# A decoder that reads its context less the last key, scores in eight array blocks, and normalises the probabilities on GpSimd

**Profiler page.** How to read it: one execution, slowest core, us unless ns; L and a number is a source line. 1 busy time by engine, 2 the same in 40 slices (tenths; PEclk the granted TensorE clock), 3 DMA queues, 4 the chain that set the end, 5 groups by cost and what they waited for, 6 DMA issues and landing times. The chain is left out here.

```text
span 4348.1 us, 100504 instructions
## 1 busy us (share of the span) xinstructions
PE 3857.8 (89%) x41564; PEld 2896.4 (67%) x41564; DVE 2601.9 (60%) x5431; ACT 1840.4 (42%) x5087; POOL 309.6 (7%) x560
## 2 busy tenths in 40 slices
PE   7986995999999999999999998659678879888866
PEld 6765984677777777777777776548545569555535
DVE  3435113777777777777777775641157757446635
ACT  2221321444555455455445444212166736346522
POOL 0000101000000000000000000020111100000000
PEclk9997997999999999999999999969899979999977
DMA  4111484001101101101111100127654410000001
GB/s 155 61 63 41 150 298 166 31 31 53 50 31 53 50 31 53 50 31 53 50 33 50 50 31 11 48 83 288 215 166 147 154 47 1 26 30 30 11 2 49
DMA packets 135347, 323.03 MB, mean 74 GB/s; under 512 B 35496, under 2 KB 94056, under 8 KB 110448
## 3 DMA queue, kind: packets, MB, share of 16 engines
q1 hardware_dynamic: 131824, 308.22, 21.2%
q0 software_dynamic: 3072, 8.39, 0.5%
HBM read 289.01 MB, written 14.94 MB: 70 GB/s over the span
## 5 line engine op out<-in xcount | busy, mean ns | idle before, releaser
L2580 ACT COPY layers_pT<-banks 128x512 f32<-128x512 f32 x384 | 227.7, 593 | 551.3 <-PE banks L2348 550.6
L2272 PE MATMUL banks<-ctx_tiles,weights_a 128*128 128x512 f32 x768 | 363.7, 596 | 0.0
L2279 PE MATMUL banks<-weights_a,ctx_tiles 128*128 128x256 f32 x1536 | 363.1, 379 | 0.0
L2573 ACT ACTIVATE layers_probs<-banks,layers_negmax 128x256 f32<-128x256 f32 x768 | 354.9, 481 | 13.7 <-DVE layers_negmax L2438 6.8
L2279 PEld LDWEIGHTS banks<-weights_a,ctx_tiles 128*128 128x128 f32 x1536 | 284.7, 190 | 76.1 <-issue 46.4
L2416 DVE TENSOR_TENSOR layers_V<-banks,rows_a 128x512 f32<-128x512 f32 x192 | 132.8, 692 | 220.5 <-PE banks L2279 216.6
L2348 PE MATMUL banks<-const,layers_probs 128*128 128x128 f32 x1536 | 244.0, 281 | 2.8 <-ACT layers_pT L2580 2.8
L2348 PEld LDWEIGHTS banks<-const,layers_probs 128*128 128x128 f32 x1536 | 171.1, 141 | 106.2 <-issue 96.2
L2437 DVE TENSOR_REDUCE layers_negmax<-banks 128x4 f32<-128x1024 f32 x192 | 233.8, 1218 | 3.0 <-PE banks L2340 2.8
L2540 ACT ACTIVATE layers_KT<-banks,layers_less_last 128x256 f32<-128x256 f32 x384 | 162.4, 481 | 157.5 <-PE banks L2272 157.5
L2340 PE MATMUL banks<-layers_KT,layers_qblk 32*64 32x256 f32 x3072 | 210.6, 388 | 0.0
(11 more groups left out here) (715 smaller groups left out, 8188.4 us busy)
## 6 DMA issues: line engine op xcount, KB each, us to landing
ctx_tiles<-in_ctx SPq DMA_DIRECT2D x65, 1028.0 KB, 5.1
weights_a<-in_L_w SPq DMA_DIRECT2D x44, 1024.0 KB, 5.3
l2x_B<-positions SPq DMA_DIRECT2D x32, 1280.0 KB, 5.9
weights_b<-in_L_w SPq DMA_DIRECT2D x32, 1024.0 KB, 5.2
weights_c<-in_L_w SPq DMA_DIRECT2D x16, 1024.0 KB, 7.2
weights_b<-in_L_xattn_w SPq DMA_DIRECT2D x12, 1024.0 KB, 7.4
l0x_key_rows<-in_ctx_rows SPq DMA_DIRECT2D x32, 256.0 KB, 2.7
ctx_tiles<-in_ctx_keys SPq DMA_DIRECT2D x32, 256.0 KB, 2.8
```

What stands on the lines that cost most here:

```text
L2272: last = mm(o.rearrange("p (j k) -> p j k", j=2), ca_wk[:, c, m * P:(m + 1) * P], keys, start=c == 0, stop=c == DC - 1)
L2279: last = mm(o[:, b * D:(b + 1) * D], E.ctx[:, tile % 2, c, first:first + P], ca_wv[:, c], start=c == 0, stop=c == DC - 1)
L2573: a(probs[:, cc, i, t], ps[:, t, i % 2 * KW:(i % 2 + 1) * KW], ACT.Exp, bias=negmax[:, cc, t, i:i + 1], accum_out=totals[:, cc, t, i:i + 1 ...
L2580: nc.scalar.copy(pT[:, k % 4].rearrange("p t c x -> p (t c x)"), ps[:, TURN]).then_inc(s["copied"], 1)
```

**Timings so far.**

| what | before |
|---|---|
| median of 3 runs | 4350.17 us (4343.62 to 4352.81) |
| time of the profiled execution | 4349.88 us |
| its span in the profile | 4348.1 us |
| PE busy | 3857.8 us (89%) |
| VectorE busy | 2601.9 us (60%) |
| ScalarE busy | 1840.4 us (42%) |
| GpSimd busy | 309.6 us (7%) |

**Task.**

```python
def mha(xq, xkv, W, B, mask):
    q, k, v = proj(xq, W[0], B[0]), proj(xkv, W[1], B[1]), proj(xkv, W[2], B[2])
    score = einsum('bhqd,bhkd->bhqk', q, k) / sqrt(DH)
    if mask is not None:
        score = where(mask[:, None] == 0, -10000.0, score)
    out = einsum('bhqk,bhkd->bhqd', softmax(score), v)
    return out.transpose(0, 2, 1, 3).reshape(bsz, -1, D) @ W[3] + B[3]
# layer: x = LN(x + mha(x, x, masked)); x = LN(x + mha(x, ctx)); x = LN(x + relu(x @ w1 + b1) @ w2 + b2)
```

**Change tried.** The first cross-attention also subtracts, on GpSimd, the last key (held first in each tile) from the 256 others and stores the result in device memory; the decoder loads those tiles instead of the context. So key and value copies need no row of their own, and the products XK are gone. Scores of a pair go into four banks of 256 columns, each of the eight products on another block of 32 rows and 64 columns of the array. GpSimd multiplies the probabilities by their reciprocal sums before the transposes, and the products with `spread` are gone. Transposes (T) and value products (PV) become jobs of the ring. The order of VectorE's and ScalarE's work around the turn of a step, and the place of two waits, are moved.

```diff
@@ joint_attention, SyncE and GpSimd
+                    if K % GB == 3:
+                        g = K // GB
+                        sp.wait_ge(s["rel_ready"], g + 1)
+                        sp.dma_start(E.ctx_rel[g], rel[:].rearrange("p c j k -> p c (j k)")).then_inc(s["rel_stored"], 16)
...
+                    for c in range(DC):
+                        last = nc.gpsimd.tensor_tensor(rel[:, c], tile[:, c, :, 1:LK], tile[:, c, :, 0:1].to_broadcast([P, GB, KW]), ALU.subtract)
+                    last.then_inc(s["rel_ready"], 1)
@@ decoder_layers, jobs
-        [("XK", None, "act"), ("S0", None, "act"), k_job(0), v_job(0)],
+        [("S0", None, "act"), k_job(0), v_job(0)],
...
+                it = step * U + u
+                if ca_unit(it - 2):
+                    at[it - 2 - 2 * U, "T", None] = len(jobs)
+                    jobs.append((step, u, "T", it - 2, "act"))
...
+                if u % 2 and ca_unit(it - 3):
+                    at[(it - 3) // 2 - U, "PV", None] = len(jobs)
+                    jobs.append((step, u, "PV", it - 3, "dve"))
@@ SyncE
-                        sp.dma_start(E.ctx[:, step % 2], A["ctx"][step % NG]).then_inc(s[f"ctx{step % 2}"], 16)
+                        sp.dma_start(E.ctx[:, step % 2, :, 0:GB * KW], E.ctx_rel[step % NG]).then_inc(s[f"ctx{step % 2}"], 16)
@@ TensorE
                         need_evacuated(pe, pos, "D1", 0)
-                        need_evacuated(pe, pos, "D2", 1)
                         for m in range(FC):
+                            if m == 4:
+                                need_evacuated(pe, pos, "D2", 1)
...
                     need(pe, "exp_done", 2 * k)
-                    for a in range(2):
-                        for r in (0, 2, 1, 3):
-                            rows, half = slice(32 * r, 32 * (r + 1)), slice(64 * (r % 2), 64 * (r % 2 + 1))
-                            last = mm(ps[half, r // 2, a * KW:(a + 1) * KW], qblk[rows, tile % 2, cc, j + a], KT[rows, tile % 2, cc, (j + a) * KW:(j + a + 1) * KW], start=True, stop=True)
+                    for r in range(4):
+                        rows = slice(32 * r, 32 * (r + 1))
+                        for a in range(2):
+                            last = mm(ps[64 * a:64 * (a + 1), r, 0:KW], qblk[rows, tile % 2, cc, j + a], KT[rows, tile % 2, cc, (j + a) * KW:(j + a + 1) * KW], start=True, stop=True)
                     last.then_inc(s["scores_done"], 1)
+                def transposes(o, k, pos, cc, j):
+                    pe.wait_ge(s["scaled"], k + 1)
...
-                    if j == GB - 1:
-                        pe.wait_ge(s["spread_ready"], k // GB + 1)
-                        for i in range(4):
-                            last = mm(ps[32 * i:32 * (i + 1), PV, D:2 * D], E.c("headcol")[:, 32 * (i % 2):32 * (i % 2 + 1)], spread[:, i // 2].rearrange("p s j q -> p (s j q)"), start=True, stop=True)
-                        last.then_inc(s["shares_done"], 1)
@@ VectorE
-                        last = v.tensor_tensor(V[:, tile % 2, KC * arg:KC * (arg + 1)], o.rearrange("p (b d) -> p b d", b=KC), E.rA[:, 0].unsqueeze(1).to_broadcast([P, KC, D]), ALU.add)
+                        last = v.tensor_copy(V[:, tile % 2, KC * arg:KC * (arg + 1)], o.rearrange("p (b d) -> p b d", b=KC))
...
+                    rate = rates[:, cc, j // 2]
+                    link(v.tensor_tensor(rate, totals[:, cc, j // 2], last_e[:, cc, j // 2], ALU.add))
+                    v.reciprocal(rate, rate).then_inc(s["rates_ready"], 1)
...
+                    if u == 0:
+                        for a in unfinished:
+                            norm_apply(*a)
+                        unfinished.clear()
...
+                        if a[3] in ("S3", "D3", "PV"):
                             put_off.append(a)
@@ GpSimd
+                    pool.wait_ge(s["rates_ready"], k // 2 + 1)
+                    at = slice(2 * (j % 2), 2 * (j % 2) + 2)
+                    nc.gpsimd.tensor_tensor(probs[:, cc, j // 2, at], probs[:, cc, j // 2, at], rates[:, cc, j // 2, at].unsqueeze(2).to_broadcast([P, 2, KW]), ALU.mult).then_inc(s["scaled"], 1)
@@ ScalarE
-                        for j in (2 * i, 2 * i + 1):
-                            seq = pos % NG * GB + j
-                            last = a(KT[:, pos % 2, m, j * KW:(j + 1) * KW], o[:, j % 2 * KW:(j % 2 + 1) * KW], ACT.Identity, bias=less_last[:, pos // NG % 2, m, seq:seq + 1])
+                        last = a(KT[:, pos % 2, m, 2 * i * KW:2 * (i + 1) * KW], o, ACT.Identity, bias=key_bias[:, m:m + 1])
...
-                        while jobs_in(it)[early:early + 1] and early < 1 + (jobs_in(it)[0][3] == "XK"):
-                            take(*jobs_in(it)[early])
-                            early += 1
+                        early = (u != 6) + (jobs_in(it)[0][3] == "T")
+                        for b in jobs_in(it)[0:early]:
+                            take(*b)
```

More of the change, by code:

```diff
@@ L246, in joint_attention @@
     T = NB
+    KW = LK - 1
     SCORE, TURN, HEAD, JOB = 0, 2, 4, 5
@@ L304, in _ @@
                         send_later()
-                    if K >= GB and K % GB == 1:
+                    if K % GB == 3:
+                        g = K // GB
+                        sp.wait_ge(s["rel_ready"], g + 1)
+                        sp.dma_start(E.ctx_rel[g], rel[:].rearrange("p c j k -> p c (j k)")).then_inc(s["rel_stored"], 16)
+                    if K >= GB and K % GB == 1 and (K + 3) // GB < NG:
                         g = (K + 3) // GB
                         sp.wait_ge(s["scores_done"], GB * (g - 1))
+                        sp.wait_ge(s["rel_ready"], g - 1)
                         load(g)
-                sp.wait_ge(s["ctx0"], 16 * (NG // 2))
+                sp.wait_ge(s["ctx0"], 16 * (NG // 2 - 1))
+                sp.wait_ge(s["rel_stored"], 16 * NG)
             @block.tensor
@@ L530, in _, with less_last @@
                     nc.gpsimd.memset(probs[:, half], 0.0).then_inc(s["zeroed"], 1)
+                def less_last(g):
+                    if not g:
+                        pool.wait_ge(value_weights[0], 16 * value_weights[1])
+                    else:
+                        pool.wait_ge(s[f"ctx{g % 2}"], 16 * ((g + 1) // 2))
+                        pool.wait_ge(s["rel_stored"], 16 * g)
+                    tile = E.ctx[:, g % 2].rearrange("p c (j k) -> p c j k", j=GB)
+                    for c in range(DC):
+                        last = nc.gpsimd.tensor_tensor(rel[:, c], tile[:, c, :, 1:LK], tile[:, c, :, 0:1].to_broadcast([P, GB, KW]), ALU.subtract)
+                    last.then_inc(s["rel_ready"], 1)
+                power(E, pool, s, 0, stats[:, 8:9], stats[:, 7:8], 1e-5)
                 for g in range(NG):
-                    power(E, pool, s, g, stats[:, 8:9], stats[:, 7:8], 1e-5)
+                    if g + 1 < NG:
+                        power(E, pool, s, g + 1, stats[:, 8:9], stats[:, 7:8], 1e-5)
+                    less_last(g)
             @block.scalar
@@ L2100, in decoder_layers @@
     U = DC * GB
-    TURN, PV, RING, RB = 2, 3, 4, 4
+    RING, RB = 4, 4
     def k_job(i):
@@ L2140, in decoder_layers @@
         KT, V = sb("KT", [2, DC, GB * KW]), sb("V", [2, VC, D])
[L2141 to L2145, removed]
+        probs, pT = sb("probs", [DC, 2, 4, KW]), sb("pT", [4, 2, KC, P])
+        negmax, totals, last_e, rates = (sb(n, [DC, 2, 4]) for n in ("negmax", "totals", "last_e", "rates"))
+        blend, attnT = sb("blend", [2, LQ]), sb("attnT", [DC, P])
+        last_v, key_bias = sb("last_v", [2, DC, NB]), sb("key_bias", [DC])
         sa_nT, sa_k, sa_v = sb("sa_nT", [DC, P]), sb("sa_k", [DC, P]), sb("sa_v", [GB, D])
@@ L2158, in decoder_layers, with ca_unit @@
         N = len(steps)
+        def ca_unit(it):
+            pos = it // U - 2
+            if not 0 <= pos < NPOS:
+                return None
+            return it - 2 * U, pos, it % U // GB, it % GB
         jobs, at = [], {}
@@ L2162, in decoder_layers @@
             for u in range(U):
+                it = step * U + u
+                if ca_unit(it - 2):
+                    at[it - 2 - 2 * U, "T", None] = len(jobs)
+                    jobs.append((step, u, "T", it - 2, "act"))
                 for kind, arg, engine in UNIT_JOBS[u]:
                     pos = parts[PART[kind]]
-                    if pos is not None and (kind not in ("X", "XK") or pos % NG == 0):
+                    if pos is not None and (kind != "X" or pos % NG == 0):
                         at[pos, kind, arg] = len(jobs)
                         jobs.append((step, u, kind, arg, engine))
+                if u % 2 and ca_unit(it - 3):
+                    at[(it - 3) // 2 - U, "PV", None] = len(jobs)
+                    jobs.append((step, u, "PV", it - 3, "dve"))
         evacuated = []
@@ L2213, in _ @@
                 for step in range(N):
-                    if 1 <= step <= NPOS:
+                    if step < NPOS:
                         if step >= 2:
```

(167 more changed lines are left out.)

42 lines of the change are left out of this document (11 added, 31 removed).

**Forecast.** The prediction took TensorE (PE) to bound the decoder. About 120 us of its work removed and a 25 us stall added gave 4350 - 120 + 25, about 4255 us, range 4210 to 4320.

**Outcome.** Faster: a run takes 1.8% less time than it did.

The changed kernel takes 4274.75 us (median of four, 4271.83 to 4279.37) against 4351.49 us before; the ratio is 0.9824, with a 95% interval from 0.9808 to 0.9840. It is faster by 77 us, inside the range forecast, short of the 95 us of its centre.

The account below looks back on a forecast made before the run.

Parts of the forecast that it names:

- TensorE bounds the decoder, so its work counts one for one: Decoder: PE is busy 399.8 of 400 us, so work taken off it shortens the kernel equally unless PE must wait.
- Eight blocks side by side, 0.4 us less for each pair, 77 us: Scores of a pair until the transposes: 1.02 us falls to about 0.55 to 0.65, for 192 pairs, 77 us.
- The shares, 0.44 us in 96 places, 42 us: Product of spread and headcol, between value product and next scores: dropping it turns 1.02 us into 0.58, saving 42 us.
- XK, six times, 4 us: Products XK in the decoder, made six times: leaving them out saves perhaps 4 us.
- A stall of half a microsecond a step where VectorE's self_shift and the maxima delay the keys' copy, 25 us: Units 3 to 5 of a step, ring of four banks now also carrying transposes and values: 25 us lost over 48 steps.
- GpSimd's scaling fits into its unit: Scaling of probabilities between exponentials and transposes: 2.4 us a pair, some 9.5 us a step, fits as transposes come a unit later.
- The subtractions in the first cross-attention, 0 to 5 us: First cross-attention: sixteen GpSimd subtractions and eight stores should hide, costing 0 to 5 us.
- The feared outcome: Scores stay at 1.02 us, crowded ring makes PE wait 2 us in 48 steps: about 4400 us; chance of slower 0.10.

**Why the prediction held, and the terms that it sized wrong.**

The kernel got 77 us faster (4351.49 to 4274.75 us) because the scores of a pair, spread over eight different blocks of the array, take TensorE 0.62 us instead of 1.02, and because the shares' products (those with `spread`) are gone. That is 118 us less over the 48 steps of the decoder; a new wait for the copy of the keys took 42 us of it back. With the scores put back on four blocks alone the kernel took 4318.29 us; with products of the shares' size put back alone, 4305.58 us.

- **TensorE bounds the decoder, so its work counts one for one.** It held as long as no wait had room: with the scores on four blocks again, a step grew by 0.97 us, about the 1.58 us of longer scores less 0.41 us by which the wait described below shrank and 0.23 us by which the last MLP product did. With 0.87 us of shares put back, a step grew by 0.62 us, the same 0.23 us being taken off there.
- **Eight blocks side by side, 0.4 us less for each pair, 77 us.** Measured 0.40 us on average, 1.58 us a step, 76 us. The strongest other reading, that blocks sharing a bank had held the scores back, fell: eight blocks on shared banks stayed at 0.62 us and four blocks on banks of their own went back to 1.02. (The order of the products changed with the blocks and was not varied by itself.) The Trainium skill, TensorEngine Tiling (Array Packing), section "Tiling Modes", lists eight tiles for products of 32 rows and 64 columns and says that different tiles work independently; these runs agree, 1.02 us falling to 0.62 with eight different tiles.
- **The shares, 0.44 us in 96 places, 42 us.** TensorE's own work fell by 0.87 us a step, 42 us. Products of that size put back cost 31 us, as part of them was covered.
- **XK, six times, 4 us.** This term was not gained. The products took 0.81 us once a layer and are gone, but at the turn of a layer the last MLP product now starts 1.88 us after the product ahead of it where it was 0.86 us, waiting for ScalarE's copies of the hidden rows. In the trace these copies now start at 1391.68 us, behind a pair's exponentials that start at 1389.77; before, they started at 1411.70, ahead of the exponentials at 1412.72. What this change of order costs was not tried by itself.
- **A stall of half a microsecond a step where VectorE's self_shift and the maxima delay the keys' copy, 25 us.** This term was sized wrong: place and cause were as predicted, but the stall was 0.87 us a step, 42 us. With the keys' copy moved ahead of the exponentials, and nothing else changed, the wait was gone and the kernel took 4229.25 us, 45 us less. The wait comes from the ring, as predicted: with the transposes in it, the product that makes the values takes over the bank of the keys, and before it took over that of the MLP's transposed input, emptied 2.67 us ahead of time. Its size comes from three things. The keys' copy had ended only 0.05 us before that product's loads in the kernel before. Shorter scores brought TensorE there 0.4 us sooner (with the scores on four blocks again the wait was 0.41 us shorter). The other half fits VectorE's two copies of a value product, which now start 0.52 us ahead of the maxima in its queue; that is read from the timeline, and self_shift and these copies were not tried by themselves.
- **GpSimd's scaling fits into its unit.** It did: 1063 ns for each of 384, and with the scaling left out the kernel took 4277.12 us, no less than with it.
- **The subtractions in the first cross-attention, 0 to 5 us.** No cost is shown. The decoder's first scores start at 774.9 us instead of 772.1, but in the traces of the five experiments, which share the subtractions, they start between 772.0 and 777.4 us.

The sum forecast was 120 us less and 25 us more; by the steps' medians, which do not show XK and the turns of layers, it came to 118 less and 42 more, 76 us in all. The feared outcome, 1.02 us for eight blocks and 2 us of waiting a step, did not come.

**What to carry to other kernels.**

When products are added to a ring of banks, work out anew whose copy each product now waits for, and read from the trace before how long ahead of time that copy was done. Here the transposes in the ring made a product wait for a copy that had been done only 0.05 us ahead of it; the work in front got shorter and the copy came later, and the wait took back 42 of 118 us. Then look at the queue of the engine that empties the bank: a copy that is ready and stands behind work that still waits can go first, at the cost of one line and for 45 us. Eight products of 32 rows and 64 columns were worth spreading over eight different blocks of the array: 0.62 us, where four blocks used twice took 1.02.

**What the runs showed of the hardware that was not expected.**

- Two row groups that fill one bank at the same time, in different halves of its partitions, took no longer than where each row group had a bank to itself: 0.62 us either way, for eight products. The Trainium skill, TensorEngine Tiling (Array Packing), section "Restrictions and Gotchas", says that different row tiles cannot access the same bank at the same time; for halves in different partitions the measured time shows no such cost, and blocks of the same partitions in one bank were not tried.
- A VectorE addition with both operands in SBUF took 1054 ns (median) while GpSimd scaled, and 426 ns in the same place without the scaling. The Trainium skill, GPSIMD Engine Reference, section "8. Key points", names contention between the two for VectorE instructions with two SBUF inputs, which agrees. Here it cost no time: without the scaling the kernel took 4277.12 us, where it took 4274.75 with it.
